# A GNN layer on one core: 38 instead of 50 node tiles finished inside the edge loop

## The edit

Of the 98 node tiles, 38 are finished inside the edge loop and not 50. `STEPS` is 131 and `HALF` is 64, so `J0` goes from 14 to 26: the first tile is taken in step 52 and not in step 28, one in every second step as before, and the last in step 126, as before. The tail has 60 tiles, five bodies of 12 and not four.

```diff
@@ -76,7 +76,7 @@
         self.DM = D + 2
         self.FLAT = self.NT * COUNT
         self.HALF = (self.STEPS - 2) // 2
-        self.FOLD = 50
+        self.FOLD = 38
         self.J0 = self.HALF - self.FOLD
```

## What the kernel has to compute

```python
h = jnp.maximum(_layernorm(x, axis=-1), 0.0)
h_src = h_hc[src]
r_uv = r_hc[edge_type]
m = clifford_linear(h_src * r_uv, msg_w, msg_b)
gate = jax.nn.sigmoid(r_uv.reshape(r_uv.shape[0], -1) @ gate_w.T + gate_b)
m = m * gate[:, :, None]
...
norm = jnp.maximum(deg_src[src] * deg_dst[dst], 1.0) ** (-0.5)
m = m * norm[:, None, None]
h_agg = jax.ops.segment_sum(m, dst, num_segments=num_nodes)
h_out = clifford_linear(h_hc + h_agg, upd_w, upd_b)
return x + h_out.reshape(num_nodes, -1)
```

## Where the time went without the edit

| | |
|---|---|
| time, median of 3 | 2347.69 us (2347.68 to 2347.81) |
| the profiled execution | 2348.42 us, span 2346.7 us |
| mean granted TensorE clock | 0.981 |
| busy: PE, PEld, DVE, ACT, POOL | 2241.1, 2190.0, 2023.2, 1880.0, 1646.6 us |
| indirect DMAs (L956) | 1563, busy 1478.5 us |
| tail (first L1416 at 2285.9 us, last at 2334.5 us) | 48 tiles |

### Profiler output for the unedited kernel

One profiled execution on the slowest core, in us unless ns is written; L12 is line 12 of the kernel. 1 busy time (PEld: TensorE's weight loads), 2 busy tenths in 40 slices (PEclk: granted clock), 3 DMA queues, 4 the chain that ended last, 5 costly groups with the idle time before them and its releaser, 6 DMA issues. The chain is left out here.

```text
span 2346.7 us, 55502 instructions
## 1 busy us (share of the span) xinstructions
PE 2241.1 (96%) x18731; PEld 2190.0 (93%) x18731; DVE 2023.2 (86%) x2734; ACT 1880.0 (80%) x2577; POOL 1646.6 (70%) x1711
## 2 busy tenths in 40 slices
PE   5899389999999999999999999999999999999999
PEld 4789289999999999999999999999999999999987
DVE  8898678888888888888888888888888888888877
ACT  6875478888888888888888888888888888888875
POOL 7733577777777777777777777777777777777731
PEclk9899689999999999999999999999999999999999
DMA  9244944554555555555555555555555555555536
GB/s 311 90 148 146 288 129 132 132 132 132 132 130 138 141 137 139 141 141 138 141 140 138 140 141 140 139 141 137 139 140 137 137 140 137 136 139 139 135 84 208
DMA packets 262813, 340.68 MB, mean 145 GB/s; under 512 B 35381, under 2 KB 210835, under 8 KB 262767
## 3 DMA queue, kind: packets, MB, share of 16 engines
q0 software_dynamic: 76768, 212.01, 34.3%
q1 hardware_dynamic: 180415, 122.83, 17.9%
q10 hardware_dynamic: 5584, 5.24, 0.8%
HBM read 299.66 MB, written 40.29 MB: 145 GB/s over the span
## 5 line engine op out<-in xcount | busy, mean ns | idle before, releaser
L956 POOL DMA_INDIRECT hrow<-h_tab,idx x1563 | 1478.5, 946 | 491.5 <-issue 463.0
L1105 PE MATMUL ps_rel<-table,one 128*128 128x258 f32 x12504 | 1610.2, 285 | 27.5 <-ACT one L1023 23.2
L1105 PEld LDWEIGHTS ps_rel<-table,one 128*128 128x128 f32 x12504 | 1544.8, 190 | 33.1 <-issue 30.7
L1015 ACT ACTIVATE one<-typ_b,rel_id 128x768 fp32r<-128x768 f16 x783 | 675.6, 929 | 2.9 <-DMA typ_b<-typ_row 2.9
L1219 DVE TENSOR_TENSOR ps_rel<-ps_rel,hrow 128x771 f32<-128x771 f32 x521 | 503.6, 967 | 191.4 <-PE ps_rel L1105 168.7
L1008 ACT CAST high<-ps_rel 128x771 fp32r<-128x771 f32 x521 | 419.5, 805 | 307.1 <-DVE ps_rel L1219 306.9
L1023 ACT ACTIVATE one<-one 128x2304 fp32r<-128x2304 f32 x261 | 557.3, 2135 | 0.0
L1225 DVE TENSOR_TENSOR low<-ps_rel,high 128x771 fp32r<-128x771 f32 x521 | 500.1, 960 | 40.5 <-ACT high L1008 23.6
L1124 PE MATMUL ps_sum<-high,member 128*128 128x258 f32 x1563 | 396.7, 282 | 2.4 <-DVE acc L1239 2.4
L1124 PE MATMUL ps_sum<-low,member 128*128 128x258 f32 x1563 | 395.9, 282 | 0.0
L1124 PEld LDWEIGHTS ps_sum<-high,member 128*128 128x128 f32 x1563 | 296.4, 190 | 2.6 <-issue 2.6
(11 more groups left out here) (140 smaller groups left out, 987.9 us busy)
## 6 DMA issues: line engine op xcount, KB each, us to landing
typ_b<-typ_row SPq DMA_DIRECT2D x261, 192.0 KB
hrow<-h_tab,idx POOLq DMA_INDIRECT x1563
base_out<-work SPq DMA_DIRECT2D x49, 256.0 KB, 2.1
work<-in_x SPq DMA_DIRECT2D x48, 256.0 KB, 2.9
acc<-in_x SPq DMA_DIRECT2D x6, 1792.0 KB, 15.3
h_tab<-acc SPq DMA_DIRECT2D x10, 899.5 KB, 10.5
acc<-base_out SPq DMA_DIRECT2D x50, 128.0 KB
out<-acc SPq DMA_DIRECT2D x50, 128.0 KB
```

The costliest lines, as they stand in the source:

```text
L956: nc.gpsimd.indirect_dma_start(rows, None, dram[table], bass.IndirectOffsetOnAxis(ap=index, axis=0)).then_inc(landed, 16)
L1015: last = nc.scalar.activation(one[:, g, k, :].rearrange("p (r n) -> p r n", r=TRI), typ_b[:, g, :, 0:2 * P], ACT.Abs, bias=t["rel_id"][:, ...
L1105: mm = nc.tensor.matmul(ps_rel[q % 2][:, m, 0:z.DM], one[:, g, k, col:col + P], t["table"][:, k, a, :], start=(k == 0 and a == 0), stop=(k ...
```

## A guess before measuring

TensorE was taken to bound the tail and GpSimd's gathers the steps without tiles: 13.0 - 6.2 = 6.8 us slower, or 3.2 us with the faster step; 6.3 us was taken, giving 2354.0 us, range 2349.5 to 2357.0 us.

## Timing with the edit

About level: a run takes 0.26% more time than it did.

The changed kernel took 2355.0 us (median of 9 executions, 2352.49 to 2357.15). The kernel before, on the same chips, took 2348.11 us (9 executions, 2347.68 to 2352.7). The ratio is 1.0026, with a 95% interval of 1.0017 to 1.0034: 6.9 us slower, 0.3%. The profiled execution took 2357.15 us, span 2355.4 us, granted clock 0.981. It is the slowest of the nine, so this one trace against the trace before shows 8.7 us and not 6.9.

The account below looks back on a forecast made before the run.

Parts of the forecast that it names:

- The tail's price: In the tail, paced by TensorE alone: twelve more tiles at about 1.08 us each add 13.0 us.
- Steps without tiles: Steps 28 to 51 in the loop: without tiles they run at GpSimd's 15.0 us, twelve gathers of 1.25 us each.
- The lead: Early in the loop: TensorE first eats up GpSimd's lead; small idle time after 500 us is the sign.
- The faster step of 14.85 us: Loop step late in the stretch without tiles, 96 x 60 / 388; if a little lead is left, saving 9.8 us.
- lower sum of 3.2 us: Whole kernel: net slowdown with the faster step, 13.0 us in the tail less 9.8 us in the loop.
- its two sums: Whole kernel: net slowdown of 6.8 us with steps of 15.0 us, or 3.2 us with steps of 14.85 us.
- The loop's saving: In steps 28 to 51: 24 x (15.26 - 15.0) = 6.2 us saved without tiles.
- The rival: Loop steps run at 14.5 us, saving 18.5 us, kernel 2342.2 us; faster by over 0.2% had 0.05.

## Review

### Why the prediction was right

The prediction was 2354.0 us, 2349.5 to 2357.0 us, with 0.68 on slower by over 0.2%; 2355.0 us was measured, 0.3% slower.

The main cause: twelve tiles moved from steps that TensorE bounds into a tail that TensorE bounds, where they cost 13 us, while the steps that they left could not get shorter than GpSimd's gathers allow, twelve in 15.0 us, so that only about 6 us came back. The number that shows it is the sign that turned. With twelve gathers in a step, 38 tiles in the loop are 6.9 us slower than 50 (2355.0 against 2348.1 us). With one gather of the twelve left out of both kernels, 38 tiles are 6.4 us faster (2333.4 against 2339.8 us).

Point by point:

- The tail's price was put at 12 x 1.08 = 13.0 us. From the tail's first staging to the end of the profile it took 60.8 us with 48 tiles and 74.2 us with 60, 13.4 us more; with 72 tiles it took 87.9 us, 13.7 us more again. With a gather left out, the same stretch was 61.5 us with 48 tiles and 73.3 us with 60, 11.8 us more. The term was right within 1.2 us.
- Steps without tiles were expected at 15.0 us, because GpSimd starts a gather every 1.25 us and a step has twelve. The trace after has 384 to 386 of the step's first kind of matmul, the type lookup with 96 in a step, in each window of 60 us from 450 to 1050 us, and 3072 in the 480 us from 600 us on: 15.0 us.
- The lead was seen rightly. In the kernel before, GpSimd's first gather starts at 296.1 us and VectorE's first multiply at 308.35 us. Steps of 14.5 us use rows faster than GpSimd's 15.0 us bring them, and about 185 us later the lead is gone: the first wait for gathered rows ends at 494.34 us. With eleven gathers in a step there is no such wait in the whole loop.
- The faster step of 14.85 us, from which the prediction took its lower sum of 3.2 us, was misread. It comes from 388 matmuls in 60 us, the mean of windows with 387 and 389; the window between them has 385, and so short a window is off by some matmuls, as its edges cut a few and fall in different parts of a step. From 500 to 720 us the kernel before has 1402, which is 15.06 us for a step, and its first seven waits for gathered rows end 15.01 us apart on average. No faster step was left once the lead was gone, so the sum was 6.8 us, nearer to the measured 6.9 us than the 6.3 us that the prediction took between its two sums.
- The loop's saving was put at 24 x 0.26 = 6.2 us. By the medians it is 13.0 to 13.4 us (the tail's price) less 6.9 us (the whole change), so 6.1 to 6.5 us. Read from the traces, from the first gather to the first staging of the tail, the loop took 1989.8 us with 50 tiles, 1984.4 us with 38 and 1977.4 us with 26: 5.4 and 7.0 us less for twelve tiles. With a gather left out it took 1980.2 us with 50 tiles and 1962.4 us with 38, 17.8 us less. These are single traces, and executions of one kernel differ by up to 5.6 us.
- The rival, that 14.5 us is the pace of a step without tiles and that the drop after 500 us passes, would have given 2342.2 us. It has the right figure for TensorE: with eleven gathers a step took 14.51 us. But with twelve gathers the pace never returned, not in steps 28 to 51 and not in steps 52 to 75 of a kernel with 26 tiles in the loop (14.97 us), which was another 7.7 us slower.
- What about a gather costs the time, the prediction had left at "GpSimd starts" them. With half of the bytes in each gather (110 instead of 214 MB in the queue) a gather held GpSimd for 0.944 us instead of 0.946 us, a step stayed at 15.0 us, and the kernel took 2352.7 us. It is GpSimd's 1.25 us from one gather to the next and not the moving of the bytes.

What stays open is why GpSimd leaves 0.30 us between two gathers: the profile shows no engine that it waits for, and no run took the gap apart. Nor did a run change the number of rows in a gather.

### What to carry to other kernels

Work on a busy engine that sits in a loop is not worth what the loop's fastest stretch suggests. Price it by the pace that the next engine allows: count that engine's instructions in stretches with and without the work, and if the count per microsecond is the same in both, that engine does not follow the step but runs at its own pace, and this pace is the floor to which the step falls. An engine with buffers ahead of it shows this only while it fills them: GpSimd started 288 gathers in the 360 us from 720 us on, with tiles, and 289 without, one in 1.25 us, but in the 700 us from 1500 us on, with tiles, it started 554, one in 1.26 us, and waited 15.1 us for indices. Its gap from start to start where it waits for nothing, 0.95 + 0.30 us, is the safer figure. Here a tile lengthened a pair of steps by 30.5 - 30.0 = 0.5 us, and cost 1.08 us in the tail; with a gather less in each step, and so without GpSimd's floor, it cost 1.5 us in the loop (17.8 us for twelve). The pace just after the loop's start, 14.5 us a step here, is the wrong one to read: the floor showed only at 494 us, after some thirteen steps.

### What the runs showed of the hardware

- A gather of 128 rows by an indirect DMA from GpSimd took 0.946 us of GpSimd with 1,028 bytes a row and 0.944 us with 512 bytes, and the next one began 1.25 us after it in both.
- Two transposes and a 256x256 product in f32 for a node tile cost 1.08 us in the tail, where the product is two matmuls of 256 columns (four records). In the loop it is four matmuls of 128 columns (eight records), and where TensorE bounds the loop a pair of steps took 2 x 15.26 us with a tile and 2 x 14.51 us without, 1.5 us more. The products themselves differ little: in one tile of the trace before, 0.89 us lie between the first of the product's eight weight loads and the next line's first, at 1101.17 and 1102.06 us, against 0.87 us for the product in the tail. 0.3 us of the difference is the wait ahead of the tile's weight loads, 3.9 us for 12 tiles; the rest of it is not taken apart.
